# A decoder layer in fp32 pieces: the first batch's rms rows, its weight loads and its rope products in another order

### What is the reference?

```python
h = x * rsqrt(mean(x * x) + 1e-6) * norm_w                 # rms norm, a factor for each token
q, k, v = rope(h @ Wq.T), rope(h @ Wk.T), h @ Wv.T
beta, ig, og = (sigmoid(h @ W.T + b) for W, b in gates)    # 3 gates x 8 heads = 24 rows
def step(M, t):                                            # the recurrence over 256 tokens
    M = M * beta[t] + ig[t] / 8 * outer(k[t], v[t])
    return M, (q[t] @ M) * og[t]
x = layernorm(x + y @ Wout.T + bout)
r = scan(lambda r, kv: 0.9 * r + kv, ctx * ctx)            # a decayed sum over tokens
x = layernorm(x + x * r)
x = layernorm(x + gelu((layernorm(x) * gamma + beta) @ w1 + b1) @ w2 + b2)   # 8 experts, tokens dealt in blocks
```

### What was edited?

In the first batch the factor of the rms norm no longer goes through DRAM to lie along a row: two TensorE products of the factors, broadcast over 24 columns, with the identity put it into a PSUM bank (`first_rms`), between v and q. The three gate weights and biases come in one load each, ahead of v's weights and without x between; x comes behind v's weights, the rope table between q and k. ScalarE squares x behind the split of v's weights, and splits half of k's weights ahead of the first gate. VectorE does both rope products and the second v of batch 0 ahead of all scans, scans 0 and 1 ahead of the gate sums of batch 1 and scans 2 to 7 behind them. GpSimd does both rotations of batch 0 ahead of its residual. TensorE turns the second half of batch 0's q and k one slot later.

```diff
     ctx_loaded = [sem(f"ctx_loaded{p}") for p in range(2)]
     w_in, tables_in, const_in = [sem(f"w_in{n}") for n in range(4)], sem("tables_in"), sem("const_in")
+    rope_in = sem("rope_in")
     ident_zero, ident_made, sums_made = sem("ident_zero"), sem("ident_made"), sem("sums_made")
...
     u_done, stats2_done, x2_done, x2_stored = sem("u_done"), sem("stats2_done"), sem("x2_done"), sem("x2_stored")
-    CONSTS = 7
+    CONSTS = 3
...
                 sp.dma_start(xT_raw[:], xT[b.index].rearrange("(k p) t -> p k t", p=P)).then_inc(xT_in, 16)
-            sp.dma_start(normw[:], norm_w).then_inc(const_in, 16)
-            load_xT(Step(0))
-            load_x(Step(0))
-            for g in range(3):
-                sp.dma_start(wg_raw[:, :, g * NH:(g + 1) * NH], wgT[g].rearrange("(k p) n -> p k n", p=P)).then_inc(const_in, 16)
-                sp.dma_start(gate_bias[g * NH:(g + 1) * NH, :], bg[g].rearrange("(n a) -> n a", a=1)).then_inc(const_in, 16)
-
             def load_w(n):
                 sp.dma_start(w_raw[n], wT[n].rearrange("(k p) n -> p k n", p=P)).then_inc(w_in[n], 16)
+
+            load_xT(Step(0))
+            sp.dma_start(normw[:], norm_w).then_inc(const_in, 16)
+            sp.dma_start(wg_raw[:], wgT.rearrange("(k p) n -> p k n", p=P)).then_inc(const_in, 16)
+            sp.dma_start(gate_bias[:], bg).then_inc(const_in, 16)
...
             def spread_rms(b):
-                sp.wait_ge(rms_stored, b.after(32, 32))
+                sp.wait_ge(rms_stored, (b - 1).after(32, 32))
                 sp.dma_start(rms_rows[:], rms_dram[b.odd].partition_broadcast(NG)).then_inc(rms_in, 16)
...
             load_w(2)
-            store_rms(Step(0))
+            load_x(Step(0))
             load_w(0)
-            spread_rms(Step(0))
+            sp.dma_start(rope_sb[:], rope.rearrange("(j p) c -> p j c", p=P)).then_inc(rope_in, 16)
             load_w(1)
+            sp.dma_start(memory_raw[:], decay).then_inc(tables_in, 16)
             load_xT(Step(1))
             load_x(Step(1))
-            sp.dma_start(rope_sb[:], rope.rearrange("(j p) c -> p j c", p=P)).then_inc(tables_in, 16)
-            sp.dma_start(memory_raw[:], decay).then_inc(tables_in, 16)
             sp.dma_start(bout_all[:, 0, :], bout.partition_broadcast(P)).then_inc(tables_in, 16)
...
                     act.wait_ge(rope_done, (b - 1).after(NT, NT))
                 else:
-                    act.wait_ge(tables_in, 16 * 3)
+                    act.wait_ge(rope_in, 16)
                 for j in range(NT):
...
             act.activation(warm[:], one[:], ACT.Sigmoid)
             x_high(Step(0))
-            square_x(Step(0))
             act.wait_ge(const_in, 16 * CONSTS)
             for k in range(KC):
                 act.activation(wg_hi[:, k, :], wg_raw[:, k, :], ACT.Copy, scale=normw[:, k:k + 1]).then_inc(w_hi, 1)
-            def weights_high(n):
+            def weights_high(n, ks=range(KC)):
                 act.wait_ge(w_in[n], 16)
-                for k in range(KC):
+                for k in ks:
                     if n < 3:
...
                 act.wait_ge(ctx_loaded[b.odd], b.pair(16, 16))
                 if b.n == 0:
-                    act.wait_ge(tables_in, 16 * 3)
+                    act.wait_ge(tables_in, 16 * 2)
                 for j in range(NT):
...
                 if b.n == -1:
                     weights_high(2)
+                    square_x(b + 1)
+                    weights_high(0)
                 if b.within(B):
                     keep_qkT(b, 0)
                 if (b + 1).within(B):
                     gate_low(b + 1)
                 if b.n == -1:
-                    for n in (0, 1):
-                        weights_high(n)
+                    weights_high(1, range(0, 2))
                 if (b + 1).within(B):
                     gate(b + 1)
                 if b.n == -1:
+                    weights_high(1, range(2, KC))
                     scale_rope(b + 1)
...
             pool.affine_select(out=diag[:, P:DW], in_=diag[:, P:DW], compare_op=ALU.not_equal, fill=1.0, base=0,
                                pattern=[[-1, L]], channel_multiplier=1).then_inc(ident_made, 1)
-            pool.wait_ge(const_in, 16 * CONSTS)
             def rms_scale(b):
                 pool.wait_ge(sumsq_done, b.after(NT, NT))
                 if b.n >= 2:
                     pool.wait_ge(rope_scaled, (b - 2).after(NT, NT))
                     pool.wait_ge(gates_tok, (b - 2).after(NT + 1, NT + 1))
-                    pool.wait_ge(rms_stored, (b - 2).after(32, 32))
+                if b.n >= 3:
+                    pool.wait_ge(rms_stored, (b - 3).after(32, 32))
                 scale = rms[:, b.odd, :]
...
                 pool.wait_ge(x_in[b.odd], b.pair(16, 16))
                 if b.n == 0:
-                    pool.wait_ge(tables_in, 16 * 3)
+                    pool.wait_ge(tables_in, 16 * 2)
                 if b.n >= 2:
...
                 if (b - 1).within(B):
                     context_low(b - 1)
+                if b.n == 1:
+                    residual(b)
                 if b.n == B:
                     split_w2(Step(0), 0)
                 if b.within(B):
                     rotate(b, 0)
+                if b.within(B):
+                    rotate(b, 1)
                 if b.n == 0:
                     residual(b)
-                if b.within(B):
-                    rotate(b, 1)
-                if (b + 1).within(B) and b.n >= 0:
+                elif (b + 1).within(B) and b.n >= 1:
                     residual(b + 1)
...
                 dve.tensor_tensor(gates_sum[:], gate_ps[0:NG, 0:L], gates_sum[:], ALU.add).then_inc(gates_added, 1)
                 dve.wait_ge(gates_added, b.after(1, 1))
-                dve.wait_ge(rms_in, b.after(16, 16))
-                dve.tensor_tensor(gates_sum[:], gates_sum[:], rms_rows[:], ALU.mult).then_inc(gates_summed, 1)
+                if b.n == 0:
+                    dve.tensor_tensor(gates_sum[:], gate_ps[0:NG, L:2 * L], gates_sum[:], ALU.mult).then_inc(gates_summed, 1)
+                else:
+                    dve.wait_ge(rms_in, (b - 1).after(16, 16))
+                    dve.tensor_tensor(gates_sum[:], gates_sum[:], rms_rows[:], ALU.mult).then_inc(gates_summed, 1)
...
                     if b.within(B) and n == 3:
                         rope_parts(b, 0)
+                        if b.n == 0:
+                            gate_v(b, 1)
+                            rope_parts(b, 1)
                         clear_f(b)
                     if b.within(B):
                         for m in SCANS.get(n, ()):
-                            if b.n != 0 or n != NH - 1:
+                            if b.n != 0 or m < 2:
                                 scan(b, m)
-                    if b.within(B) and n == 6:
+                    if b.within(B) and n == 6 and b.n != 0:
                         gate_v(b, 1)
                 if (b - 1).within(B):
                     y_low(b - 1, KC - 1)
-                if b.within(B):
+                if b.within(B) and b.n != 0:
                     rope_parts(b, 1)
-                if b.n == 0:
-                    for m in SCANS[NH - 1]:
-                        scan(b, m)
                 if b.n == -1:
...
                     split_hidden(Step(0), 1)
                 if b.n == 0:
+                    for m in range(2, NH):
+                        scan(b, m)
                     weights_low(3)
                 if b.n == -1:
                     weights_low(1)
-                    dve.wait_ge(tables_in, 16 * 3)
+                    dve.wait_ge(tables_in, 16 * 2)
                     dve.tensor_copy(sums[:].rearrange("p a t -> p (a t)"), memory_raw[:, 0:2 * P]).then_inc(sums_made, 1)
...
                     mm = pe.matmul(gate_ps[0:LOW_ROW + NG, 0:L], wg_parts[:, k, :], xT_hi[b.odd][:, k, :],
                                    start=False, stop=k == KC - 1)
+                if b.n >= 1:
+                    mm.then_inc(gates_ps, 1)
+
+            def first_rms():
+                pe.wait_ge(rms_done, 1)
+                for j in range(NT):
+                    mm = pe.matmul(gate_ps[0:NG, L + j * P:L + (j + 1) * P], rms[:, 0, j:j + 1].broadcast_to([P, NG]),
+                                   ident[:], start=True, stop=True)
                 mm.then_inc(gates_ps, 1)
...
             def project_share(b, g):
+                if b.n == 0 and g == KC:
+                    first_rms()
                 j, n, k = g // (3 * KC), (2, 0, 1)[g // KC % 3], g % KC
...
                 elif k == 0 and n == 2:
                     pe.wait_ge(v_done, b.after(NT, 1))
+                elif k == 0 and n == 0 and j == 0 and b.n == 1:
+                    pe.wait_ge(rope_done, (b - 1).after(NT, NT))
                 elif k == 0 and n == 0 and j == 0 and b.n >= 2:
...
                     project_share(b, 3 * n + 1)
                 late_turn = b.n <= B - 1
```

(16 more changed lines are left out.)

### Where does the old version spend its time?

The page is one execution under the profiler, slowest core; times in us unless marked ns, Lnnn a source line. Parts: engine busy times, 40 slices in busy tenths (PEclk is TensorE's granted clock), DMA queues, the critical chain, the costliest instruction groups (busy, mean ns, idle before and its releaser), DMA issues.

```text
span 1334.8 us, 17886 instructions
## 1 busy us (share of the span) xinstructions
PE 1294.9 (97%) x6330; PEld 1015.0 (76%) x6330; DVE 758.3 (57%) x1256; ACT 506.0 (38%) x723; POOL 682.3 (51%) x405
## 2 busy tenths in 40 slices
PE   4799999999999999979999999999999999999998
PEld 3677777777777777757888888888888888888886
DVE  3888888888888888883334342343333433432424
ACT  4333333333333333364343443534333434334330
POOL 1644555445455555436627438537465284375561
PEclk6899999999999999989999999999999999999999
DMA  6433322333333332413413506206125053071220
GB/s 201 137 111 112 105 91 97 104 111 111 111 111 111 111 111 81 174 47 120 165 64 130 194 0 236 88 8 252 64 95 201 26 191 131 0 260 64 68 91 31
DMA packets 108588, 150.69 MB, mean 113 GB/s; under 512 B 10112, under 2 KB 52096, under 8 KB 108544
## 3 DMA queue, kind: packets, MB, share of 16 engines
q1 hardware_dynamic: 108544, 150.10, 33.2%
HBM read 133.16 MB, written 16.92 MB: 112 GB/s over the span
## 4 chain that ended last, share of the span: by engine, by line
PE 84%; DVE 6%; issue 5%; DMA 2%; ACT 1%; POOL 0%; SPq 0%; DVEq 0%; POOLq 0%; ACTq 0%
PE qk_ps L84 8%; PE qk_ps L86 8%; PE qk_ps L85 8%; PE v_ps L84 5%; PE v_ps L86 5%; PE v_ps L85 5%; PE gate_ps L84 4%; PE gate_ps L86 4%; PE gate_ps L85 4%; PE y_ps L86 3%; PE y_ps L85 3%; PE s_ps L84 3%; PE y_ps L84 3%; PE s_ps L86 3%; PE s_ps L85 3%
## 5 line engine op out<-in xcount | busy, mean ns | idle before, releaser
L772 POOL TENSOR_TENSOR rot<-rot 128x1024 f32<-128x1024 f32 x32 | 88.3, 2758 | 188.5 <-DVE rot L951 188.5
L850 POOL TENSOR_TENSOR w_lo<-w_raw,w_hi 128x2048 fp32r<-128x2048 f32 x31 | 143.4, 4626 | 73.0 <-ACT w_hi L655 72.8
L842 POOL TENSOR_TENSOR w_lo<-w_raw,w_hi 128x2048 fp32r<-128x2048 f32 x32 | 147.8, 4619 | 20.5 <-ACT w_hi L665 20.5
L926 DVE TENSOR_TENSOR_SCAN decays<-f_all,diag 128x384 f32<-128x384 f32 x128 | 152.6, 1243 | 0.6
L1082 DVE CAST yT_hi<-v_ps 128x512 fp32r<-128x512 f32 x62 | 42.9, 692 | 182.8 <-ACT v_ps L688 182.8
L1082 DVE CAST yT_hi<-gate_ps 128x512 fp32r<-128x512 f32 x62 | 42.9, 692 | 182.0 <-ACT gate_ps L688 182.0
L84 PE MATMUL qk_ps<-wqkv_hi,xT_parts 128*128 128x512 f32 x256 | 108.2, 422 | 9.8 <-DVE wqkv_lo L888 9.8
L688 ACT ACTIVATE gate_ps<-gate_ps,b_cols 128x512 f32<-128x512 f32 x64 | 42.2, 660 | 190.4 <-PE gate_ps L86 190.4
L814 POOL TENSOR_TENSOR rstd_b<-mean_var_b,ln_eps_b 128x4 f32<-128x4 f32 x15 | 3.0, 202 | 212.6 <-DVE mean_var_b L1070 212.6
L84 PE MATMUL v_ps<-xnT_hi,w_hi 128*128 128x512 f32 x256 | 102.1, 399 | 0.0
L86 PE MATMUL qk_ps<-wqkv_hi,xT_parts 128*128 128x512 f32 x256 | 101.9, 398 | 0.0
(11 more groups left out here) (226 smaller groups left out, 3170.0 us busy)
## 6 DMA issues: line engine op xcount, KB each, us to landing
w_raw<-in_w SPq DMA_DIRECT2D x64, 1024.0 KB, 7.4
f_all<-f_dram SPq DMA_DIRECT2D x16, 1024.0 KB, 4.8
xT_raw<-in_xT SPq DMA_DIRECT2D x16, 512.0 KB, 6.0
x_both<-in_x SPq DMA_DIRECT2D x16, 512.0 KB, 4.8
f_all<-f_dram SPq DMA_DIRECT2D x16, 512.0 KB, 5.9
c_both<-in_ctx_in SPq DMA_DIRECT2D x16, 512.0 KB, 6.5
x_dram<-res SPq DMA_DIRECT2D x16, 512.0 KB, 7.3
x_both<-x_dram SPq DMA_DIRECT2D x8, 1024.0 KB, 5.3
```

What stands on the lines that cost most here:

```text
L772: pool.tensor_tensor(a, a, rot_b[j], ALU.add).then_inc(rot_done, 1)
L842: pool.tensor_tensor(w2_lo[s % 2][:], w2_raw[s % 2][:], w2_hi[s % 2][:].bitcast(F32), ALU.subtract)\
L850: pool.tensor_tensor(w1_lo[s % 2][:], w1_raw[s % 2][:], w1_hi[s % 2][:].bitcast(F32), ALU.subtract)\
L926: dve.tensor_tensor_scan(decays[:, n, :], f_all[:, n, :], diag[:], 0.0, ALU.mult, ALU.add).then_inc(decay_done, 1)
```

### How long did it take before?

| what | before |
|---|---|
| median of the timed runs | 1338.41 us |
| the profiled execution: its own time, and its span | 1336.99 us, 1334.8 us |
| TensorE busy over the span | 1294.9 us (97%) |
| VectorE, ScalarE, GpSimd busy | 758.3, 506.0, 682.3 us |
| first gate matmul, first v matmul | 10.40, 13.68 us |
| w_q: first use on ScalarE; first q matmul | 25.45, 29.00 us |
| last of the spread rows of beta in, first scan | 41.06, 41.22 us |
| granted clock of TensorE, 10 to 20, 20 to 30, 50 to 60, 70 to 140 us | 0.54, 0.63, 0.67, 1.00 |
| v's first 12 matmuls: start to start | 0.43 us (from 33 us on: 0.23 us) |

### What was predicted before the run?

In the first batch TensorE waits for operands, then VectorE sets the end; everything behind is TensorE-bound. Second-pair scores 11 us earlier, less 2 us of low clock, give 9 us: 1338.4 - 9 = 1329.4 us, range 1323 to 1335.

### Did it help?

About level: a run takes 0.35% less time than it did.

The changed kernel takes 1334.53 us, the median of six runs (1331.18 to 1335.44); the kernel before took 1338.2 us beside it (six runs). The ratio is 0.9965, 95% interval 0.9953 to 0.9978: faster by 0.35%, 3.7 us, where 9 were forecast.

A forecast was written before the change was run, and what follows sets the result against it.

The forecast's parts named there:

- the sum: Whole kernel: scores of batch 0's second head pair 11 us earlier, less 2 us for a low clock, 9 us gained.
- That the store of the rms factors held q back: First batch: store issued at 10.81 us, dependent transfer at 19.60, w_q crawling beside it; TensorE waited 9.83 us until 29.00.
- Start of v near 11.5, w_q split by 15.5, k's wait 1 us or less: First batch's loads: v starts near 11.5 us instead of 13.68, w_q split by 15.5, k by 21.6, wait at most 1.
- Eight scans of 12 to 13 us, 2 us for the gate sums: VectorE in batch 0: eight scans take 12 to 13 us, were 13.8; gate sums with a wait for rms rows add 2.
- 2 us given back to a low clock: TensorE idles some 8 us before the second pair's scores; matmuls then 0.43 instead of 0.23 us apart for about 4 us.
- Everything behind is the same TensorE-bound work: Behind batch 0's second-pair scores: the same TensorE-bound work, so the 9 us gain stays.
- The way to a slower kernel: First batch: loads land as late as before, scans behind the second rope product hold back scores about 5 us: 1343; slower 0.05.

### Why the direction and the time held, and one step did not

The forecast was 1329.4 us, range 1323 to 1335; 1334.53 lies at its upper edge, and the gain was 3.7 us where 9 were forecast. That the time is still within the range is in part luck: no term of the sum stood for the 8.1 us that were lost again between 62 and 81 us, and two of the six runs (1335.03 and 1335.44) lay above it.

**The main cause.** Without the way through DRAM for the first batch's rms factors TensorE reaches the first turn of q and k 9.7 us earlier (35.85 against 45.55 us). The other new orders of the same batch then take 7.7 us of it back by 92 us, so the two profiled executions are 2.1 us apart in span and the medians 3.7. Six scans and four splits of w_out stand in one run on VectorE, and beside them GpSimd's add of bias and x for batch 0, which the change put behind both rotations, takes 10.03 us where it needs 2.4. The loads of batch 2 wait for it in the one DMA-issuing queue until 53.34 us, and in the end TensorE waits 4.34 us ahead of the scores of batch 0's last head pair. With the add alone moved ahead of the second rotation the kernel took 1327.89 us; with only the scans put back into their old order, which lets the add through in 3.00 us, 1325.7 us.

**That the store of the rms factors held q back: right.** With that store and its load put back, and all else of the change kept, the kernel took 1346.59 us, 12 us more, and q waited 13.15 us again. The other changes ahead of the first turn are worth nothing without this one: the turn came at 47.53 us, later than before the change. There the store went out at 13.66 us, before the change at 10.81.

**Start of v near 11.5, w_q split by 15.5, k's wait 1 us or less: nearly right.** Measured 12.17, 16.16 and 1.17 us. The projections of the two halves of batch 0 ended near 27.6 and 36.0 us, 2.5 later than forecast. 0.7 of that is k's later start (22.30 where 21.6 was said). The rest, by estimate 1.8 us, is nine matmuls at 0.43 us and not 0.23, with a granted clock of 0.53 from 24 to 27 us. A kernel that differs only by one small clear behind 40 us was granted 1.00 there, and 0.97 against 0.60 from 15 to 18 us, and came to the first turn at 33.38. So up to 2.5 us of the differences between these executions is luck with the clock.

**Eight scans of 12 to 13 us, 2 us for the gate sums: the parts were off, the sum held.** The eight scans, which make the tables of beta products, took 3.96 + 5.18 = 9.1 us, since GpSimd stood beside six of them. The gate sums didn't wait for their rms rows (1.2 us in all). On the other hand TensorE waited 5.09 us ahead of the first scores, not for VectorE's weighings but for ScalarE, whose copy of q and k stood behind batch 1's gate, which waits for all eight scans of batch 0. The second scores came at 54.99 where 54 was said: 10.1 us won against 11.

**2 us given back to a low clock: right in size, but earlier.** The forecast took them off behind the second scores. TensorE was granted 0.51 from 50.5 to 55 us, and the first scores and six matmuls took 4.4 us. An estimate from the same instructions at full clock (0.86 us for the scores, 1.5 for six matmuls) is 2.4. This fell ahead of the second scores, so it is already in the 10.1 us, and at the third scores the lead was still 10.1 where the sum has 9.

**"Everything behind is the same TensorE-bound work": this is the step that failed.** It was so up to the third scores (lead 10.1 us) and again from 92 us on, but not between. The forecast put the cost of any wait behind the second scores at nothing. The fourth scores of batch 0 waited 4.34 us for weighings that stood on VectorE behind the first scans of batch 1; these had waited for the late beta rows of batch 1 and for its first rope product. The rope product in turn stood behind ScalarE, which waited until 58.30 us for the late x^T of batch 2. Half clock followed (0.66 granted from 70 to 80 us), and the lead fell to 2.0 us. With GpSimd's add moved ahead the fourth scores didn't wait at all. With the beta rows alone sent ahead of the loads of batch 2 the kernel took 1333.41 us, so it wasn't they alone.

The rows of before had the hint: scans at 1.6 to 1.9 us beside GpSimd's work are the sign of two engines that take turns. The forecast used that as a price for VectorE only, and didn't ask what ten such instructions without a break do to GpSimd, and which transfer waits for GpSimd there. The Trainium skill, "SBUF — State Buffer", section "Who interferes with whom", says that a VectorE instruction with two inputs in SBUF contends with a GpSimd instruction that reads SBUF. Its section "SBUF: two separate sides" says that whichever of the two starts first has the shared ports for its whole instruction. The 2.40 us alone and 10.03 beside the scans agree with the contention. That the wait can last over ten VectorE instructions in a row, and not one, is what the trace adds. It needn't last so long: before the change the same add was issued during the second of five scans in a row and took 3.03 us, and the third scan took 3.07 us in its place.

**The way to a slower kernel** was loads as late as before. They weren't. Its other half, that scans held behind the second rope product leave VectorE idle and hold back what follows, did happen: VectorE had 4.64 us of work from 30 to 40 us. With the add already moved ahead, putting the scans back as well took 2.3 us off the way from the first turn of batch 0 to the turn of batch 1's second half (48.3 to 46.0 us).

### What carries over to other kernels?

When a head start is won early, follow it past the next hand-over of each buffer before counting it as kept: here an add off the critical path held the load queue, and 8 of 10 us were gone 26 us later. A long unbroken run of VectorE instructions with two SBUF inputs can cost GpSimd the whole run (10.03 us here, though 3.03 in another order); put GpSimd's work into VectorE's idle stretch, and look in the trace at what VectorE does when it is issued. And one tiny store that the whole load queue waits behind can cost more (12 us here) than a few matmuls that take its place (0.62 us).

### What did the runs show of the hardware?

- GpSimd's add of 128x1024 f32 took 2.40 us alone, and 10.03, 10.04, 10.03 and 10.07 us in four kernels where it was issued during the product of the gate sums, with six scans and four splits behind that. A clear of one element within the run changed nothing. Issued during a scan it took 3.00 us with the gate sums behind that scan, and 3.03 and 3.04 us in two kernels with another scan behind it. Why it then gets in and otherwise stands stays open.
- A scan of 128x384 took 0.86 us in the run beside which GpSimd stood, and 1.98 (the mean of two) beside GpSimd's rotation, which itself took 3.12 us and not 2.40.
- From the issue of the store of 256 four-byte factors to the next transfer that depends on it went 8.2 us in the kernel with the rms factors put back through DRAM (13.66 to 21.82 us), and 8.8 us before the change. The 1 MB load of w_q issued behind that store was 12.7 and 13.7 us under way, against 8.8 in the changed kernel.
